# A cross-attention block and a memory head on one core: a second load for the rank constants, earlier scatters, and a new order of all steps

## The chip, the cores and the metric

The kernel runs on one core of a Trainium2 chip, as one program in which the five engines (PE = TensorE, DVE = VectorE, ACT = ScalarE, POOL = GpSimd, SP = SyncE, which here only issues DMAs) have streams of their own, tied by semaphores. The metric is the time of one execution in device microseconds. Lower is better.

## What is computed

The input is 2048 tokens (32 sequences of 64) of 256 numbers each, a context of 128 numbers for each token, a type for each token, and weights, all in float32. Layer 0 is an attention block with two experts, layer 1 a gated memory:

```
vm  = type[t] == 1 and type[t+1] == 1                 # which expert a token takes
q,k,v = split(where(vm, rms(x) @ v_qkv, rms(x) @ l_qkv))
ctx = causal attention of 16 heads of 16, rotary q and k
h1  = x + where(vm, ctx @ v_dense, ctx @ l_dense)
h2  = h1 + (cross attention of 16 heads of 8, q = rms(h1) @ cq_w, k,v = context @ ckv_w) @ cdense_w
h3  = h2 + where(vm, mlp(rms(h2); v_*), mlp(rms(h2); l_*))      # silu(gate) * up, then down; 688 wide
mem = context @ W_mem.T;  a = softmax(h3 . mem / 16) @ mem
out = rms(h3 + sigmoid([h3, a] @ W_gate + b) * a)
```

## The kernel before

Tokens go in 16 tiles of 128 (N_TILES), two tiles to a group, a tile being two sequences. A token needs one expert only. So the kernel sorts tokens by expert: the rows of tiles 4 to 15 are scattered by POOL into x_rows in HBM (x_sort), read back as sorted tiles (q_in on SP), multiplied with the weights of one expert, stored to qkv_rows (q_st) and gathered again in the order of tokens (get). Tiles 0 to 3 are multiplied with both experts' weights (N_BOTH = 4), so that attention can start before the sort is done. The MLP does the same with h2_rows and h3_rows (sort, m_in, m_out, h3_in), 17 tiles m = 0 to 16. Products with large weights are done as three products of high and low parts (split_product); wsplit makes these parts, hi on ACT and lo on DVE, from weights that SP loads through four stages (load_w).

The slot of each row comes from counts. route_t (L966) makes the expert's mask from the types; rank on PE (L1626) counts with the triangle C_UP and with ones; on DVE rank, rank2, rank3 (L1056 to L1066) turn the counts into slot_q for the rows of x, and rank4, rank5, rank6 into slot_i for the MLP. DVE's pos (L939) makes masks and the positions for the rope table. All of these read the constants cst: ident is loaded first (load_id), the rest in a second load (load_cst, 188.5 KB).

The order of all work is written out by hand in ORDER (L381): for each of ten sections (W0 to W7, MID, L1) and each engine a list of steps name:index. run (L605) calls them in that order, and every engine works strictly through its list, each step waiting for its semaphores. W0 and W1 hold the sort, the qkv products and the first two groups of attention; W2 to W7 a group of attention (tiles 2n, 2n+1) and two MLP tiles each; MID the rest of the MLP; L1 the memory layer. SP's list is a queue of DMA issues: an issue that waits holds all behind it. The attention of a tile is qkT, score_a, score, probT, pv, ctxT, dense, h1T, cproj, cscore_a, cscore, cprobT, cpv, cctxT, cdense; an MLP tile is miT, gu0 to gu2, hT0, hT1, down. x_sort (L1335) waits for rank, for the zeroed end of x_rows, and for all three loads of x rows (ld_xs, L1340).

## Time and profile before

| what | value |
|---|---|
| three runs | 463.79, 465.40, 465.65 us, median 465.4 |
| the profiled execution's own span | 474.5 us |
| PE (matmul) busy | 413.4 us, 87% |
| DVE busy | 353.4 us, 74% |
| ACT busy | 246.2 us, 52% |
| POOL busy | 130.4 us, 27% |
| DMA | 39.44 MB, mean 83 GB/s |

The span goes from the first to the last instruction of one profiled execution, and is longer than the runs without a profile. Busy shares are means over the span; a matmul's end is modelled. A wait is put down to the event that came last by the trace; "issue" and "remote" mean that the trace names no instruction of an engine here as releaser.

### The profile page before, as it was taken

How to read it: one execution, taken by the hardware profiler on the slowest of the kernel's cores; microseconds unless marked ns; L12 is line 12 of the kernel's file. 1: busy time of each engine (PE TensorE's matmuls, PEld its weight loads, DVE VectorE, ACT ScalarE, POOL GpSimd, SP SyncE). 2: the span in 40 equal slices, each digit the busy share in tenths (PEclk: the TensorE clock that was granted, in tenths of full speed). 3: DMA queues.
4: the chain of work that ended last, by engine and by line, in shares of the span. 5: the costliest groups of instructions: out<-in, count | busy, mean ns of one | idle time of the engine just before them, and what ended most of it. 6: DMA issues, size and time to landing. Idle time of an engine off the chain costs nothing. (4 is left out here: it accounts for less than half of the span.)

```text
span 474.5 us, 10882 instructions
## 1 busy us (share of the span) xinstructions
PE 413.4 (87%) x3844; PEld 329.4 (69%) x3844; DVE 353.4 (74%) x810; ACT 246.2 (52%) x707; POOL 130.4 (27%) x246
## 2 busy tenths in 40 slices
...
GB/s 229 248 79 79 134 78 187 247 207 181 156 24 35 99 44 60 15 32 82 44 57 57 25 101 46 2 90 12 168 12 1 68 22 12 57 77 57 33 79 88
DMA packets 27458, 39.44 MB, mean 83 GB/s; under 512 B 3984, under 2 KB 21520, under 8 KB 27408
## 3 DMA queue, kind: packets, MB, share of 16 engines
...
q14 instruction: 17, 0.14, 0.1%
HBM read 25.12 MB, written 13.63 MB: 82 GB/s over the span
## 5 line engine op out<-in xcount | busy, mean ns | idle before, releaser
L1158 DVE TENSOR_REDUCE mx<-xyz 128x8 f32<-128x512 f32 x64 | 43.7, 682 | 13.6 <-PE xyz L1515 12.1
L1542 PE MATMUL xyz<-cst,E 128*128 128x128 f32 x256 | 37.0, 282 | 12.5 <-ACT E L834 7.2
L1160 DVE TENSOR_TENSOR E<-xyz,mx 128x512 f32<-128x512 f32 x64 | 44.2, 691 | 2.2
L1542 PEld LDWEIGHTS xyz<-cst,E 128*128 128x128 f32 x256 | 28.4, 142 | 20.7 <-ACT E L834 11.9
L870 ACT ACTIVATE th<-b_ps,mrh 128x256 f32<-128x256 f32 (+1 forms) x45 | 20.1, 449 | 42.2 <-PE b_ps L1672 42.1
L1515 PE MATMUL xyz<-kT,qT 32*64 32x128 f32 (+1 forms) x768 | 35.1, 317 | 4.6 <-PE xyz L1515 4.0
L1669 PE MATMUL b_ps<-w_gu_hi,ms_hi 128*128 (+2 forms) x90 | 36.6, 407 | 1.9 <-DVE hid L1244 1.6
L1556 PEld LDWEIGHTS xyz<-vb,kT 128*64 128x64 f32 x1024 | 33.2, 143 | 5.3 <-issue 4.8
L1556 PE MATMUL xyz<-vb,kT 128*64 128x18 f32 (+1 forms) x1024 | 35.0, 223 | 1.2 <-DVE kT L1210 0.5
L1669 PE MATMUL b_ps<-w_gu_lo,ms_hi 128*128 (+2 forms) x90 | 33.4, 371 | 0.0
L261 POOL TENSOR_TENSOR qk<-E 128x256 f32<-128x256 f32 x16 | 14.0, 877 | 65.9 <-DVE E L1140 65.7
L1515 PEld LDWEIGHTS xyz<-kT,qT 32*64 32x64 f32 x768 | 19.1, 130 | 17.7 <-PE xyz L1515 9.5
L1383 POOL TENSOR_TENSOR mvar<-mss,pow_eps 128x1 f32<-128x1 f32 x17 | 3.2, 189 | 94.1 <-ACT m_sqr L850 88.7
L1423 PE MATMUL b_ps<-w_qkv_hi,xs_hi 128*128 (+2 forms) x68 | 25.5, 376 | 2.9 <-DVE xs_lo L1099 2.3
L801 ACT ACTIVATE E<-E 128x512 f32<-128x512 f32 x32 | 19.9, 629 | 15.7 <-DVE E L1160 14.2
L1423 PE MATMUL b_ps<-w_down_hi,hidT_hi 128*128 (+1 forms) x90 | 26.6, 295 | 0.2 <-DVE hidT_lo L1254 0.2
L1236 DVE SCALAR_TENSOR_TENSOR th<-th,b_ps 128x256 f32<-128x256 f32 (+1 forms) x45 | 17.4, 386 | 11.6 <-ACT th L870 11.1
L1672 PE MATMUL b_ps<-w_gu_hi,ms_lo 128*128 (+2 forms) x90 | 26.0, 370 | 0.0
...
L1424 PE MATMUL b_ps<-w_down_lo,hidT_hi 128*128 (+1 forms) x90 | 25.1, 279 | 0.0
L1425 PE MATMUL b_ps<-w_down_hi,hidT_lo 128*128 (+1 forms) x90 | 25.1, 279 | 0.0
L834 ACT ACTIVATE E<-E,rstd 128x512 f32<-128x512 f32 x32 | 22.0, 715 | 5.6 <-DVE E L1160 5.4
...
## 6 DMA issues: line engine op xcount, KB each, us to landing
...
```

Source lines behind the costliest of these rows:

```text
L834: act.activation(E[t][:, b * 512:(b + 1) * 512], E[t][:, b * 512:(b + 1) * 512], ACT.Exp, scale=rstd[:, 1, t:t + 1]).then_inc(S["cexp"], 1)
L870: act.activation(th[i % 2][:, 0:w], m_banks(m)[j % 2][:, 0:w], ACT.Tanh, scale=mrh[:, m % 2:m % 2 + 1]).then_inc(S["th_ready"], 1)
L1158: dve.tensor_reduce(mx[:, t, heads], s, AX.X, ALU.max).then_inc(max_ready, 1)
L1160: dve.tensor_tensor(E[t][:, b * 512:(b + 1) * 512].rearrange("p (h k) -> p h k", k=SEQ), s, mx[:, t, heads].unsqueeze(2).to_broadcast([P, ...
L1423: pe.matmul(o, sh, mh, start=start, stop=False)
L1424: pe.matmul(o, sh, ml, start=False, stop=False)
L1425: return pe.matmul(o, sl, mh, start=False, stop=stop)
L1515: last = pe.matmul(xy[t][q, hp, o:o + w], qT[t][rows, c, q], kT[t][rows, (2 * c + b) * w:(2 * c + b + 1) * w], start=not masked, stop=True ...
L1542: last = pe.transpose(xy[t][:, a // 4, (a % 4) * P:(a % 4 + 1) * P], E[t][:, a * P:(a + 1) * P], ident)
L1556: last = pe.matmul(yz[t][q, a, 0:2 * (hd + 1)], pT[t][:, k, q], vb[t][:, b, a, :, HD - hd:HD + 1], start=True, stop=True)
L1669: pe.matmul(o, ms[m % 2][0][:, c, :], weights(s, c), start=(c == 0 and s == 0), stop=False)
L1672: last = pe.matmul(o, ms[m % 2][1][:, c, :], weights(0, c), start=False, stop=(c == HC - 1))
```

## The change

Four things are changed, and the rest is names.

The constants are laid out anew: C_UP, C_NEXT, C_IOTA, C_THR and C_ROPE (179 columns) come first and are one load, load_rk, the second issue of SP; route_t and table wait for it and not for load_cst. The masks for PE (ident_h, ident_q, causal_h, block_h) leave pos and become a step masks, which DVE does behind the first rope; score_a waits for it. The copy of the counts moves behind the first compare of place_in_expert, and the memset of ones on POOL goes ahead of the loads of the positions. The three loads of x rows get a semaphore each, and x_sort waits for the one it needs; the semaphores of b_gate and w_norm become part of ld_wb, and the two of the zeroed rows become one.

```diff
-C_ID, C_H16, C_H8, C_CAUS, C_BLK, C_ROPE, C_IOTA, C_NEXT, C_UP, C_THR, C_END = np.cumsum(
-    [0, P, 2, 4, SEQ, P, 2 * HD, 1, 1, P, N_SLOT]).tolist()
+C_UP, C_NEXT, C_IOTA, C_THR, C_ROPE, C_ID, C_H16, C_H8, C_CAUS, C_BLK, C_END = np.cumsum(
+    [0, P, 1, 1, N_SLOT, 2 * HD, P, 2, 4, SEQ, P]).tolist()
...
+            def load_rk(n, t):
+                sp.dma_start(cst[:, 0:C_ID], d["consts"][:, 0:C_ID]).then_inc(S["ld_rk"], 16)
...
+                if k0 == 0:
+                    dve.wait_ge(S["rank_ps"], 1)
+                    dve.tensor_copy(tally[:, :, :, :].rearrange("p s a i -> p (s a i)"), B[1][:, 0:4 * N_TILES]).then_inc(S["tally_ready"], 1)
+                    dve.wait_ge(S["tally_ready"], 1)
...
-                    pool.wait_ge(S["ld_xs"], 16 * N_SORT // 4)
+                if i % 4 == 0:
+                    pool.wait_ge(S[f"ld_xs{i // 4}"], 16)
...
             def score_a(n, t):
                 pe.wait_ge(S["qT_ready"], tl(n, t))
-                if not first(n):
+                if first(n):
+                    pe.wait_ge(S["route_t_ready"], 3)
+                else:
                     pe.wait_ge(S["h2_ready"], tl(n, t) - 2)
```

The fourth thing is ORDER: the lists of all engines are new in nearly all sections. The beginning of W0 on SP and DVE, all of W0 on POOL, and PE and DVE in W3 stand here, and some places that the prediction names.

```diff
 W0 sp
-load_types:0 load_ln:0 load_id:0 q_in:0 q_in:1 load_cst:0 load_w:0 load_w:1 load_w:2 load_w:3
-load_xs:2 q_in:2 load_ca:0 load_zero:0 load_w:4 load_w:5 load_xs:3 q_in:3 load_xs:1 load_wa:0 load_w:7
-q_in:4 q_in:5 q_in:6 load_w:6 load_w:9 load_x:0
+load_types:0 load_rk:0 q_in:0 q_in:1 load_w:0 load_ln:0 load_cst:0 load_id:0 load_w:1 load_w:2
+load_w:3 load_zero:0 load_wa:0 q_in:2 load_w:4 load_xs:1 load_xs:2 load_xs:3 load_zero:1 q_in:3
+load_w:5 load_w:7 load_ca:0 load_w:6 load_x:0 q_in:4 q_in:5 q_in:6
 W0 dve
-route_t:0 pos:0 q_T:0 wsplit:0 wsplit:1 rank:0 table:0 wsplit:2 wsplit:3 q_out:0 rank2:0 q_T:1 rank3:0
-q_out:1 rope:0 q_T:2 q_out:2 q_out:3 rope:1 qkT:0 qkT:1 q_out:4 score:0 score:1 q_out:5 probT:0
-probT:1 q_T:3 pv:0 rank4:0 wsplit:4 pv:1 wsplit:5 q_out:6 ctxT:0 ...
+route_t:0 pos:0 rank:0 wsplit:0 rank2:0 wsplit:1 q_T:0 wsplit:2 wsplit:3 q_T:1 rank3:0 table:0
+q_out:0 q_out:1 q_T:2 rope:0 q_out:2 q_out:3 masks:0 rope:1 qkT:0 qkT:1 rank4:0 q_out:4 score:0
+score:1 q_out:5 probT:0 probT:1 wsplit:4 pv:0 q_T:3 wsplit:5 ctxT:0 q_out:6 pv:1 wsplit:6 dense:0 ...
 W0 pool
-q_sq:0 q_sq:1 x_sort:4 x_sort:5 x_sort:6 rope:0 x_sort:7 rope:1 q_sq:2 x_sort:8 x_sort:9 x_sort:10
-x_sort:11 x_sort:12 x_sort:13 x_sort:14 x_sort:15 q_sq:3 q_sq:4 q_sq:5 q_sq:6 dense:0 dense:1
+q_sq:0 q_sq:1 x_sort:4 x_sort:5 x_sort:6 rope:0 x_sort:7 x_sort:8 rope:1 x_sort:9 q_sq:2 x_sort:10
+x_sort:11 x_sort:12 x_sort:13 x_sort:14 x_sort:15 q_sq:3 q_sq:4 q_sq:5 q_sq:6 dense:0 dense:1
 W3 pe
-miT:2 qkT:7 score_a:6 score_a:7 score:6 gu0:2 score:7 gu1:2 gu2:2 probT:6 probT:7 hT0:2 hT1:2 pv:6
-pv:7 miT:3 ctxT:6 ctxT:7 down:2 dense:6 dense:7 h1T:6 gu0:3 h1T:7 cproj:6 cproj:7 cscore_a:6
-cscore_a:7 cscore:6 cscore:7 gu1:3 gu2:3 cprobT:6 cprobT:7 hT0:3 hT1:3 cpv:6 cpv:7 down:3 cctxT:6
-cctxT:7 qkT:8 cdense:6 cdense:7
+cdense:5 score_a:6 qkT:7 score:6 score_a:7 score:7 gu0:2 gu1:2 probT:6 probT:7 gu2:2 hT0:2 pv:6
+hT1:2 pv:7 ctxT:6 miT:3 down:2 dense:6 ctxT:7 gu0:3 dense:7 h1T:6 gu1:3 cproj:6 h1T:7 cscore_a:6
+cscore:6 gu2:3 cproj:7 hT0:3 cscore_a:7 cscore:7 hT1:3 cprobT:6 cprobT:7 cpv:6 cpv:7 down:3
+cctxT:6 cctxT:7 miT:4 qkT:8 cdense:6
 W3 dve
-qkT:6 qkT:7 miT:2 down:1 score:6 gu0:2 score:7 gu1:2 gu2:2 probT:6 probT:7 hT0:2 hT1:2 pv:6 pv:7
-ctxT:6 ctxT:7 miT:3 down:2 dense:6 dense:7 gu0:3 cscore:6 cscore:7 gu1:3 gu2:3 cprobT:6 cprobT:7 hT0:3
-hT1:3 rope:8 cpv:6 cpv:7 rope:9 cdense:6 cdense:7
+miT:2 down:1 cdense:5 qkT:7 score:6 score:7 gu0:2 gu1:2 probT:6 probT:7 gu2:2 pv:6 hT0:2 hT1:2
+pv:7 ctxT:6 miT:3 down:2 ctxT:7 dense:6 dense:7 gu0:3 gu1:3 cscore:6 gu2:3 cscore:7 hT0:3 cprobT:6
+hT1:3 cprobT:7 rope:8 cpv:6 cpv:7 rope:9 miT:4 cdense:6
 W6 pe, the cross attention
-cproj:12 cproj:13 cscore_a:12 cscore_a:13 cscore:12 cscore:13 gu0:9 gu1:9 cprobT:12 cprobT:13 gu2:9
+cproj:12 h1T:13 cscore_a:12 cscore:12 cproj:13 cscore_a:13 cscore:13 gu2:9 hT0:9 cprobT:12 cprobT:13
 W6, W7 sp
-m_in:8 load_x:12 load_ca:12 m_in:9 m_out:7 m_out:8 | m_in:10 m_out:9 load_x:14 load_ca:14 m_in:11 ...
+m_in:8 m_in:9 m_out:7 load_ca:12 m_in:10 load_ca:14 | load_x:12 load_x:14 load_cb:0 m_out:8 m_out:9 ...
```

In MID mem:1 moves up next to mem:0, ahead of down:12, and mem:7 moves behind the first two h3T in L1. In L1 gates, fuses and fins alternate more.

## Rows read from the trace of the kernel before

**Rows 1.** Busy us and count by stretch: PE, PEld, DVE, ACT, POOL; granted clock; DMA.

```profile
30.00:40.00 10.00, 6.47 (x90) 4.33 (x90) 5.82 (x9) 2.69 (x6) 7.26 (x10) 1.00 0.23 80
...
40.30:50.50 10.20, 8.01 (x74) 6.21 (x76) 6.96 (x15) 4.09 (x11) 1.81 (x4) 0.50 0.30 94
...
430.00:460.00 30.00, 30.00 (x168) 23.09 (x167) 20.43 (x68) 19.18 (x88) 13.63 (x26) 1.00 0.19 58
```

**Rows 2.** Waits of PE from 130 to 410 us: total, times, longest.

```profile
PE xyz L1542 <- ACT E L834: 5.3, 12, 1.1
...
PE xyz L1515 <- PE xyz L1515: 3.4, 5, 1.2
...
PE xyz L1591 <- DVE h L1188: 3.1, 4, 0.9
```

**Rows 3.** Timeline of DVE at the beginning: start, us, instruction, [idle before].

```profile
6.65 0.24 DVE L972 SCALAR_TENSOR_TENSOR route_t<-hot_t,cst 128x16 f32<-128x16 f32 x1 [4.04 <-DMA cst<-in_consts_dram]
...
7.13 0.23 DVE L942 CAST ident_h<-cst 128x128 bf16<-128x128 f32 x1
...
7.95 0.21 DVE L950 CAST late<-late 64x128 f32<-64x128 int32 x1
...
16.54 0.47 DVE L1116 TENSOR_SCALAR qkv<-xyz,q_part 128x256 f32<-128x256 f32 x1
...
21.60 0.17 DVE L1054 TENSOR_TENSOR slot_q<-rk 128x12 int32<-128x12 f32 x1
```

**Rows 4.** DMA issues: instruction, count, KB each, us to landing.

```profile
cst<-in_consts_dram SPq DMA_DIRECT2D x1, 188.5 KB, 3.5
...
cst<-in_consts_dram SPq DMA_DIRECT2D x1, 64.0 KB, 2.6
...
late<-in_pos_dram POOLq DMA_DIRECT2D x2, 16.0 KB, 2.9
```

**Rows 5.** Timeline of DVE from 22 to 50 us.

```profile
22.96 0.69 DVE L1138 TENSOR_TENSOR E<-qkv,rope 128x512 f32<-128x512 f32 x1
...
33.61 0.69 DVE L1158 TENSOR_REDUCE mx<-xyz 128x8 f32<-128x512 f32 x1 [2.69 <-PE xyz L1515]
...
46.80 0.43 DVE L990 TENSOR_TENSOR hid<-cst 128x256 f32<-128x256 f32 x1
...
49.54 0.69 DVE L1004 TENSOR_REDUCE rk<-hid 128x32 f32<-128x512 f32 x1
```

**Rows 6.** Timeline of POOL from 22 to 41 us.

```profile
22.06 1.09 POOL L1341 DMA_INDIRECT x_rows<-over_gu_hi,slot_q  x1 [10.00 <-DVE slot_q L1054]
...
26.85 1.46 POOL L1341 DMA_INDIRECT x_rows<-over_gu_hi,slot_q  x1 [0.28 <-POOL qk L261]
...
39.86 0.97 POOL L1341 DMA_INDIRECT x_rows<-over_gu_hi,slot_q  x1 [0.30 <-issue]
```

**Rows 7.** Timeline of all engines after 42 us, and of PE at 55 us.

```profile
42.28 0.80 SPq L624 DMA_DIRECT2D xq<-x_rows  x2
...
42.31 0.75 DVE L1120 SCALAR_TENSOR_TENSOR qkv<-b_ps,q_part,qkv 128x512 f32<-128x512 f32 x1 [2.38 <-remote]
...
42.31 1.09 ACT L806 ACTIVATE kT<-xyz 128x512 f32<-128x512 f32 x2 [1.72 <-remote]
...
55.07 0.41 PE L1461 MATMUL b_ps<-cst,xq 128*128 128x128 f32 x2
```

**Rows 8.** Groups of instructions of the page: busy, mean ns; idle before.

```profile
L1158 DVE TENSOR_REDUCE mx<-xyz 128x8 f32<-128x512 f32 x64 | 43.7, 682 | 13.6 <-PE xyz L1515 12.1
...
L1160 DVE TENSOR_TENSOR E<-xyz,mx 128x512 f32<-128x512 f32 x64 | 44.2, 691 | 2.2
...
L834 ACT ACTIVATE E<-E,rstd 128x512 f32<-128x512 f32 x32 | 22.0, 715 | 5.6 <-DVE E L1160 5.4
```

**Rows 9.** Timeline of all engines at the end of PE's work.

```profile
464.67 1.03 PE L1773 MATMUL b_ps<-w_gate,over_att 128*128 128x256 f32 x4
...
465.74 0.42 DVE L1283 TENSOR_TENSOR over_att<-b_ps,b_gate 128x256 f32<-128x256 f32 x1
```

More of the change, by code:

```diff
@@ L440, in xattn_kernel @@
[L440 to L441 removed]
+                    cctxT:3 m_sq:0 fold:0 miT:0 qkT:5 rope:4 rope:5 score:4 gu0:0 score:5 probT:4 probT:5 gu1:0 ctxT:4
+                    ctxT:5 gu2:0 h1T:4 m_sq:1 cproj:4 hT0:0 h1T:5 hT1:0 cproj:5 dense:4 miT:1 cscore:4 dense:5 gu0:1
+                    cprobT:4 cscore:5 gu1:1 cprobT:5 gu2:1 hT0:1 cctxT:4 hT1:1""",
@@ L446, in xattn_kernel @@
+                    cprobT:4 rope:6 cprobT:5 gu1:1 cpv:4 gu2:1 cpv:5 hT0:1 hT1:1 cdense:4 qkT:6 rope:7""",
                 pool="""
-                    rope:4 rope:5 m_sq:0 sort:2 sort:3 m_sq:1 get:6 get:7 dense:4 dense:5""",
+                    rope:4 rope:5 sort:2 get:6 m_sq:0 m_sq:1 sort:3 dense:4 get:7 dense:5""",
                 pe="""
-                    miT:0 cdense:3 qkT:4 qkT:5 score_a:4 score:4 score_a:5 score:5 gu0:0 gu1:0 probT:4 probT:5 gu2:0 pv:4
-                    pv:5 hT0:0 hT1:0 ctxT:4 ctxT:5 down:0 dense:4 dense:5 h1T:4 h1T:5 miT:1 cproj:4 cproj:5 cscore_a:4
@@ L453, in xattn_kernel @@
+                    cctxT:4 hT1:1 qkT:6 cdense:4 cctxT:5 down:1 miT:2""",
             )),
@@ L491, in xattn_kernel @@
+                    cscore:8 cscore_a:9 cscore:9 gu0:5 gu1:5 cprobT:8 cprobT:9 gu2:5 hT0:5 cpv:8 cpv:9 cctxT:8 hT1:5
+                    down:5 miT:6 cctxT:9 qkT:10""",
             )),
@@ L493, in xattn_kernel @@
                 sp="""
-                    m_in:6 m_out:4 load_x:10 m_in:7 load_ca:10 m_out:5 m_out:6""",
+                    m_out:4 load_x:10 m_in:6 load_ca:10 m_in:7 m_out:5 m_out:6""",
                 act="""
-                    m_sq:6 hT1:5 rope:10 cctxT:8 rope:11 cctxT:9 qkT:10 miT:6 qkT:11 gu0:6 m_sq:7 score:10 gu1:6 score:11
-                    probT:10 probT:11 gu2:6 hT0:6 hT1:6 ctxT:10 ctxT:11 h1T:10 miT:7 m_sq:8 cproj:10 dense:10 dense:11
-                    h1T:11 gu0:7 cproj:11 gu1:7 gu2:7 cscore:10 cscore:11 cprobT:10 cprobT:11 hT0:7 hT1:7 rope:12 cctxT:10
@@ L504, in xattn_kernel @@
                 pool="""
-                    sort:7 rope:10 rope:11 sort:8 sort:9 m_sq:6 m_sq:7 m_sq:8 dense:10 dense:11 get:12 get:13""",
+                    sort:7 rope:10 m_sq:6 rope:11 sort:8 dense:10 sort:9 dense:11 get:12 m_sq:7 get:13 rope:12""",
                 pe="""
-                    miT:6 cdense:9 qkT:11 score_a:10 score:10 gu0:6 score_a:11 score:11 gu1:6 gu2:6 probT:10 probT:11
-                    hT0:6 pv:10 pv:11 hT1:6 ctxT:10 ctxT:11 down:6 dense:10 dense:11 h1T:10 miT:7 cproj:10 h1T:11 gu0:7
@@ L530, in xattn_kernel @@
+                    dense:13 h1T:12 gu1:9 cproj:12 h1T:13 cscore_a:12 cscore:12 cproj:13 cscore_a:13 cscore:13 gu2:9
+                    hT0:9 cprobT:12 cprobT:13 cpv:12 cpv:13 cctxT:12 hT1:9 cdense:12 qkT:14 down:9 miT:10 score_a:14""",
             )),
```

287 lines of the change are left out of this document (143 added, 144 removed).

## The prediction, made before the change was run

> **What bounds the kernel now.** I read the busy times by stretch first. PE is the bound from the middle on: it is busy in all 30.00 us of 430 to 460 [rows 1]. At the beginning nothing is: between 30 and 40 us PE works 6.47 us of 10 and DVE 5.82, and then from 40.3 to 50.5 PE's granted clock is 0.50, so the work there runs at the lower of the two clock levels (1.2 GHz) right behind a stretch in which PE had idled [rows 1]. The waits of PE between 130 and 410 us come next. The longest are the transposes of the cross-attention probabilities (cprobT, L1542) behind ACT's exponentials, 5.3 us in 12 waits, the strips of scores behind their own first half, 3.4 us, and the transposes of h1 (h1T, L1591) behind DVE's additions, 3.1 us [rows 2]. Most is waited a little at a time. So there are two places in which a new order can give time: the idle beginning, and these small waits; the last stage has none to give.
>
> The profiled span is 474.5 us, and the trace shows nothing outside it. The three runs without a profile have a median of 465.4 us, 0.981 of the span, so I make the sum on the span and scale it with that.
>
> **The rank chain.** Scattering rows needs the slots that DVE computes from the token types. Today that chain starts when the constants land, at 6.65, and slot_q is ready at 21.60 + 0.17 = 21.8 us [rows 3]. The constants (188.5 KB) take 3.5 us to land and are the sixth issue; the new load of the rank constants (179 columns, 89.5 KB) is the second, at about 1.2 us, and should take between the 2.6 us of the 64 KB load and these 3.5 us [rows 4], so route_t can be had by 3.8 to 4.7 us. That is not what comes next on DVE, though: pos:0 stays ahead of rank:0 and waits for the positions, which POOL asks for after one more memset than now; two issues by about 2.6 us and 2.9 us to land [rows 4] give some 5.5 us. The beginning therefore moves by 1.2 us and not by 2.9. Out of the chain go the masks (7.13 to 7.95, about 0.8 us) and q_out:0 (0.47 us) [rows 3]; the table's copy goes too, for little. Sum 1.2 + 0.8 + 0.5 = 2.5 us: slot_q near 19.3. The four weight splits stay in the chain, and PE's first products now follow rank2; that puts them back by about 2 us, while the second row of products no longer waits for ACT's q_out. I count the two as even, with 1.3 us sooner and 0.5 us later as ends for DVE's first rope, which starts at 22.96 today [rows 5]. The masks then cost their 0.8 us between rope:0 and rope:1, and are wanted by score_a only, behind it.
>
> **The scatters.** POOL issues the first at 22.06 and the last of twelve at 39.86, each 0.97 us and 0.30 us of issue [rows 6]. Nine of them now stand ahead of q_sq:2 instead of four, but two rope additions stand between, and these wait for DVE; q_sq:2 itself now waits for ACT behind qkT:1. Six issues (6 x 1.27 = 7.6 us) remain behind it instead of eight (10.2 us); with q_sq:2 between 0 and 1.3 us later, the last scatter comes 1.3 to 2.6 us sooner. I take 1.9. Who waits for it? SP's q_in:4 does, at 42.28; but PE reads those rows at 55.07 only, without an idle time ahead of it [rows 7]. On PE's path the scatter is thus hidden, save for one thing: DVE and ACT both stand still until 42.31, for 2.4 and 1.7 us, and the trace names nothing of this kernel as releaser [rows 7]; SP goes on at the same moment. The two waits end with the last scatter, and I let them move with it: -1.9 us on the path (0 if the coincidence is one, -2.4 if they vanish). The split of the semaphore of the row loads (ld_xs1 to ld_xs3) only lets the first scatter go before the last rows are in, which is inside this.
>
> One of the scatters' issues took 1.46 us beside DVE's work, while the first, beside it too, took 1.09 and the last 0.97 [rows 6]. Were all twelve like that one, the scatters would end 12 x (1.46 - 0.97) = 5.9 us later, which is the fourth rival. (The Trainium skill has a rule for that: SBUF — State Buffer, "SBUF: two separate sides", says that the descriptors of a DMA issued by POOL are written over ports that DVE can lock, so that such a DMA starves beside DVE's work. The trace bears it out in that one row at most.)
>
> **The second ranking.** rank4 (46.80 to 49.54 + 0.69 = 50.2, so 3.4 us of DVE) goes ahead of the first scores, where DVE today waits 2.69 us for PE [rows 5]. If qkT:1 ends as today (within the 1.3 and 0.5 us above), 3.4 us of rank4 and one q_out put the first maximum where it is now, at 33.61. Its cover is the wait for PE's scores; without it the cost would be up to 3.4 us. Where it leaves, DVE stood beside products of PE at the low clock, so that nothing ended on it directly; what is gained is that the following splits, whose reads PE and ACT need later, move up. Ends 0 and -3.4; I take -1.0, nearer to 0, as PE and not DVE was the busier there (8.01 us of 10.2) [rows 1].
>
> **The clock.** PE will still idle in front of the scores, which DVE now delays rather than hurries, so I forecast that the clock falls again, worth 0. If it stayed up, the 8.01 us of PE work between 40.3 and 50.5 would need about half; since PE has idle time in it for DVE, at most 3 us would come back. (The Trainium skill, TensorE: Matmul & The Clock Gate, "What's actually happening": an idle array is gated to half rate, and activity releases it. The trace agrees, 0.50 after the idle stretch.)
>
> **The steady part.** The new PE order staggers the two tiles of a group: in W2 to W7 something stands between dense of a tile and h1T (hT0 and cproj, gu, down). All of the 3.1 us of these waits can go [rows 2]: -3.1, the other end being 0. The same stagger pulls the second tile's cross scores behind its own cproj and often behind half of the MLP, and leaves less work between them and the transposes. One tile's cross softmax is 2 x (0.682 + 0.691) us on DVE and 0.715 us for the last exponential, 3.5 us [rows 8]. In W3 and W6 (hT1, or gu2 and hT0, then cprobT of the first tile) about 1.5 to 2.5 us of that is uncovered, in W4 1.5 us, in W5 and W7 about 0.9, in W2 little: some 7.8 us where 5.3 us are waited now: +2.5, between -5.3 (all covered) and +7 (each second tile uncovered for 2.0 us). The waits of the score strips stay (score_a and score still neighbours in W2, W4, W5, W6). Queues: on SP load_x:12 goes behind load_ca:14, which waits for ctxT:13, but PE has hT1, down, miT and dense ahead of DVE's use of it; POOL's sort and m_sq steps change places while POOL is mostly idle; the merged semaphores (six loads of ld_wb, dram_zero 32) wait for loads issued tens of us before. I cost all three at 0.
>
> **The last stage.** PE's final gate ends at 464.67 + 1.03, and DVE takes it at 465.74, at once [rows 9]. Nothing is backed up on DVE there, so the smoother order of gates and fuses gives 0; mem:1 earlier and mem:7 later exchange PE work between a wait for DMA and the full stretch: 0, with +1 and -1 as ends.
>
> **Sum.** -1.9 - 1.0 - 3.1 + 2.5 + 0 = -3.5 us: span 471.0, times 0.981 = 462.0 us, 0.7% under the median.
>
> **Rivals.**
> 1. The scatter is hidden anyway and the pause at 42.3 is not its doing; rank4 gives nothing: only -3.1 + 2.5 = -0.6, 464.8 us. For it: PE reads the rows 13 us later [rows 7]. Against: DVE, ACT and SP going on together.
> 2. The new sequence does what an order can: half of PE's waits from 130 to 410 go (the list sums to about 20 us, of which the three above are 11.8 [rows 2]), and the clock stays up. -1.9 - 1.0 - 10.2 - 3.0 = -16.1, 449.6 us if all of it comes, some 455 if two thirds do; I take 455. For it: DVE is free for much of this. Against: PE is busy for over 9 of 10 us in most stretches already.
> 3. Slower: the staggered tiles leave cprobT of the second tile bare. From about 10 us on in that one wait (today 5.3) it eats all that the h1T waits and the beginning give. With the whole 3.5 us bare instead of 0.9 in W1, W3, W4 and W6, +10.4, against -1.9 - 1.0 - 3.1: +4.4, 469.7 us. For it: in W1 and W3 two or three short steps stand between. Against: MLP steps can slip in where hid is ready.
> 4. All scatters, now beside DVE's splits and ropes, take 1.46 us each: 5.9 - 2.5 = 3.4 us later instead of 1.9 sooner, and the pause with them: -3.5 + 1.9 + 3.4 = +1.8 at first, and 3.4 more if q_T:4, now needed sooner, waits: up to +5.2, 470.5 us.
>
> **How the numbers follow.** My forecast has 0.38 (own range 458.5 to 466), rivals 0.18, 0.22, 0.17 and 0.05. A measurement can tell about 0.5%, 2.3 us: below 463.1 is faster, above 467.7 slower. Faster: 0.27 of the forecast's 0.38, 0.03 of the first, all 0.22 of the second, 0.52. Same: 0.10 of the forecast, 0.13 of the first, 0.03 of the third, 0.26. Slower: 0.14 of the third, 0.05 of the fourth, 0.03 of the rest, 0.22. The range goes from 452.5, which leaves the best part of the second out, to 470, which leaves the worst of the third and fourth.
>
> **What would show it.** Slot_q near 19 us, the first scatter right behind it, the last issue near 38; rank4 inside the stretch before the first L1158, that one within 1 us of 33.6; no wait named L1591 <- DVE h of over 1 us in sum between 130 and 410, and L1542 <- ACT E L834 at 7 to 9 us. The prediction is wrong if that last sum goes past 10 us, if the clock holds through 40 to 50 us, if the pause of DVE and ACT doesn't follow the last scatter, or if the last stage has PE idle.

## The result, and the profile after

The changed kernel is a little slower: 467.36 us median of 20 runs (463.46 to 471.60) against 464.84 of 20 runs of the kernel before, ratio 1.0051 [1.0028, 1.0073]. A second comparison on another chip gave 1.0064 [1.0025, 1.0103]. The forecast was a gain of 0.7%, 462.0 us; the time lies inside the predicted range, on the wrong side of no change. Ratios leave disturbed runs out, so one may differ a little from the quotient of two medians.

The profiled execution of the changed kernel took 469.21 us, its span is 467.2. The kernel before, profiled a second time (e1), has a span of 459.5, 15 us less than the execution on which the prediction rests. A span is not longer than an execution's time as a rule: in e1 and all the later profiles it is about 2 us shorter (459.5 for 461.62 here), so the 474.5 us point to one long execution, and not to what a profile adds. In what follows "before" in a fence is this second profile. Line numbers: before's L1158, L1160, L1515, L1542, L1591, L1725, L834 are L1167, L1169, L1524, L1553, L1602, L1736, L840 in the changed kernel; the experiments built from the changed kernel have other numbers again (its L1169 is L1075 there, its L1736 L1642).

The page of the changed kernel, groups that answer to [rows 8] (busy, mean ns, idle before and what ended most of it):

```profile
L1167 DVE TENSOR_REDUCE mx<-xyz 128x8 f32<-128x512 f32 x64 | 43.8, 684 | 7.2 <-PE xyz L1524 6.8
L1169 DVE TENSOR_TENSOR E<-xyz,mx 128x512 f32<-128x512 f32 x64 | 44.3, 692 | 2.2
...
L840 ACT ACTIVATE E<-E,rstd 128x512 f32<-128x512 f32 x32 | 22.4, 718 | 7.5 <-DVE E L1169 7.5
```

The instructions cost what they cost; the 7.2 us of idle ahead of L1167 look like a gain of 6.4 us on the 13.6 of [rows 8], but the second profile of before has 6.8 there. That part of the first profile was its own.

**The beginning.** The timeline of the changed kernel, DVE and then POOL:

```profile
18.35 0.17 DVE L1066 TENSOR_TENSOR slot_q<-rk 128x12 int32<-128x12 f32 x1
...
27.94 1.41 DVE L267 TENSOR_TENSOR kT<-xyz,cst 128x256 f32<-128x256 f32 x4
29.26 0.42 DVE L998 TENSOR_TENSOR hid<-cst 128x256 f32<-128x256 f32 x1
...
32.99 0.68 DVE L1167 TENSOR_REDUCE mx<-xyz 128x8 f32<-128x512 f32 x1
...
18.82 1.09 POOL L1350 DMA_INDIRECT x_rows<-over_gu_hi,slot_q  x1 [2.06 <-DMA h_rows<-m_sqr]
...
25.81 2.59 POOL L1350 DMA_INDIRECT x_rows<-over_gu_hi,slot_q  x1 [0.30 <-issue]
...
38.74 0.97 POOL L1350 DMA_INDIRECT x_rows<-over_gu_hi,slot_q  x1 [0.30 <-issue]
```

Slot_q is ready at 18.5 (forecast 19.3), rank4 runs from 29.26 on, right behind qkT:1 (L267), and the first maximum comes at 32.99, with no wait ahead of it and within 1 us of [rows 5]; the last scatter is issued at 38.74 (forecast near 38). One scatter took 2.59 us, none of the others more than 1.10. All this is as ordered. The same stretch of before (e1), DVE and then POOL:

```profile
28.16 1.41 DVE L267 TENSOR_TENSOR kT<-xyz,cst 128x256 f32<-128x256 f32 x4
...
31.34 0.69 DVE L1158 TENSOR_REDUCE mx<-xyz 128x8 f32<-128x512 f32 x1 [0.75 <-PE xyz L1515]
...
39.97 0.42 DVE L1176 TENSOR_TENSOR att<-xyz,rec 128x256 f32<-128x256 f32 x1
40.31 0.42 DVE L990 TENSOR_TENSOR hid<-cst 128x256 f32<-128x256 f32 x1
...
39.52 0.97 POOL L1341 DMA_INDIRECT x_rows<-over_gu_hi,slot_q  x1 [0.30 <-issue]
```

Here the last scatter is issued at 39.52, and DVE goes straight on. The pause of 2.4 us in [rows 7] isn't in this execution, so there was nothing to be gained by an earlier last scatter. The wait for the scores, which was to cover rank4, is 0.75 us here and not the 2.69 us of [rows 5]: the first maximum of e1 comes at 31.34, so that against this profile rank4 puts it back by 1.65 us, though the changed kernel's DVE ends qkT:1 0.2 us sooner (27.94 + 1.41 against 28.16 + 1.41). Nor does its clock fall there; the stretches that answer to [rows 1] (busy us of PE, PEld, DVE, ACT, POOL, granted clock), before (e1) and then changed:

```profile
40.00:50.00 10.00, 7.26 (x70) 5.70 (x69) 8.85 (x22) 3.52 (x12) 2.64 (x6) 1.00 0.51 157
```

```profile
40.00:50.00 10.00, 9.85 (x111) 8.84 (x112) 9.63 (x27) 7.07 (x21) 2.84 (x6) 1.00 0.46 137
```

What does differ is where PE's first products start. Timeline of PE, before (e1) and changed:

```profile
11.34 0.56 PE L1423 MATMUL xyz<-w_qkv_hi,xs_hi 128*128 128x256 f32 x1
```

```profile
14.04 0.79 PE L1432 MATMUL xyz<-w_qkv_hi,xs_hi 128*128 128x512 f32 x1 [4.55 <-DVE xs_lo L1108]
```

They come 2.7 us later (DVE's first rope does not: it starts at 21.83 in the changed kernel and at 22.62 in e1): rank, rank2 and a second weight split stand on DVE ahead of q_T:0, whose low part PE waits for. By the last addition of the first group (cdense:1 on DVE) the changed kernel is 2.5 us behind, 79.44 + 0.42 = 79.86 against 76.60 + 0.75 = 77.35:

```profile
76.60 0.75 DVE L1219 TENSOR_TENSOR h<-xyz,h 128x256 f32<-128x256 f32 x2
```

```profile
79.44 0.42 DVE L1228 TENSOR_TENSOR h<-xyz,h 128x256 f32<-128x256 f32 x1
```

By that mark DVE has worked 69.89 us in the changed kernel and 67.57 us in e1. So nearly all of the 2.5 us is work that the new order does ahead of the mark and the old one behind it.

**The steady part.** Waits of PE from 130 to 395 us (in total, times, longest), before (e1) and changed, to be read against [rows 2]:

```profile
PE xyz L1542 <- ACT E L834: 5.4, 12, 1.1
PE xyz L1591 <- DVE h L1188: 3.1, 4, 0.9
...
PE xyz L1542 <- ACT E L801: 0.6, 3, 0.2
```

```profile
PE xyz L1553 <- ACT E L840: 2.7, 5, 1.0
PE xyz L1553 <- ACT E L807: 1.8, 6, 0.8
PE xyz L1524 <- ACT qT L834: 1.5, 4, 0.4
```

The waits for h1 are gone. Those of cprobT (behind ACT's L834, now L840) have not grown to 7.8 us but fallen to 2.7. Those of probT, the transposes of the self-attention (L801, now L807), have grown from 0.6 to 1.8, and the scores wait 1.5. All waits of the list together fall from 14.8 to 8.9 us. Yet one of the five, of 0.96 us at 195.89 with 0.32 behind it, has this after it (windows of the changed kernel):

```profile
196.00:198.50 2.50, 2.18 (x44) 1.77 (x45) 2.50 (x6) 1.57 (x4) 0.00 (x0) 1.00 0.34 105
198.50:202.00 3.50, 3.50 (x44) 3.46 (x41) 3.40 (x11) 0.15 (x2) 0.89 (x1) 0.51 0.00 0
202.00:205.40 3.40, 3.40 (x17) 3.40 (x17) 0.66 (x2) 0.45 (x2) 0.88 (x1) 0.50 0.03 5
205.40:208.00 2.60, 2.60 (x30) 1.82 (x28) 2.17 (x7) 1.62 (x6) 0.53 (x1) 1.00 0.01 3
```

For 6.8 us PE is busy without a gap, at a granted clock of 0.50, 1.2 GHz instead of 2.4. The tail of W6 has another such stretch from 318 us on.

**The seam.** The memory layer starts with rows that POOL gathers from h3_rows once the last MLP tile is stored. First transposes of such rows on PE (h3T:0, and h3T:1 in e1), before (e1) and changed, and the windows around it in the changed kernel:

```profile
400.63 0.44 PE L1725 MATMUL xyz<-cst,over_gu_hi 128*128 128x128 f32 x2 [1.23 <-DMA over_gu_hi<-h_rows,slot_i]
401.97 0.44 PE L1725 MATMUL xyz<-cst,over_gu_hi 128*128 128x128 f32 x2 [0.90 <-DMA over_gu_hi<-h_rows,slot_i]
```

```profile
406.34 0.44 PE L1736 MATMUL xyz<-cst,over_gu_hi 128*128 128x128 f32 x2 [3.01 <-DMA over_gu_hi<-h_rows,slot_i]
...
402.00:406.00 4.00, 1.33 (x12) 1.14 (x10) 0.00 (x0) 1.20 (x2) 1.97 (x2) 1.00 0.19 54
406.00:413.60 7.60, 5.95 (x26) 4.91 (x27) 1.03 (x4) 2.17 (x8) 3.79 (x4) 0.55 0.30 86
```

The two steps mem:1 and mem:7 that covered the wait stand elsewhere now, the first wait is 1.8 us longer (0.9 us longer than both waits of e1 together, and in one piece), and the clock falls behind it. From the last down to the last gate, both on DVE, before takes 451.11 - 395.21 = 55.90 us and the changed kernel 459.17 - 400.46 = 58.71:

```profile
394.79 0.42 DVE L1261 TENSOR_TENSOR xm<-b_ps,xm 128x256 f32<-128x256 f32 x1 [1.05 <-PE b_ps L1425]
...
450.69 0.42 DVE L1283 TENSOR_TENSOR over_att<-b_ps,b_gate 128x256 f32<-128x256 f32 x1
```

```profile
400.04 0.42 DVE L1270 TENSOR_TENSOR xm<-b_ps,xm 128x256 f32<-128x256 f32 x1 [1.05 <-PE b_ps L1434]
...
458.76 0.41 DVE L1291 TENSOR_TENSOR over_att<-b_ps,b_gate 128x256 f32<-128x256 f32 x1
```

### The profile page after: what moved, and what is told of

Read it like the earlier page. It is cut to its first block, busy times and chain, and to the rows that moved or that the text cites. A ratio compares the mean times of both kernels' runs of the same rounds, so it can differ in the third digit from the quotient of the medians.

```text
span 467.2 us, 10884 instructions
## 1 busy us (share of the span) xinstructions
PE 418.0 (89%) x3844; PEld 332.7 (71%) x3844; DVE 357.0 (76%) x810; ACT 246.6 (53%) x707; POOL 136.1 (29%) x246
## 4 chain that ended last, share of the span: by engine, by line
PE 71%; DVE 17%; ACT 4%; issue 3%; DMA 3%; POOL 0%; POOLq 0%; ACTq 0%; DVEq 0%; SPq 0%
PE xyz L1524 7%; PE b_ps L1680 6%; PE xyz L1567 6%; PE b_ps L1432 5%; PE b_ps L1434 4%; PE b_ps L1433 4%; PE xyz L1553 4%; DVE E L1169 4%; DVE mx L1167 4%; PE b_ps L1683 3%; PE xyz L1432 3%; PE xyz L1433 3%; PE xyz L1434 3%; PE xyz L1784 2%; PE xyz L1782 2%
## 5 line engine op out<-in xcount | busy, mean ns | idle before, releaser
L1167 DVE TENSOR_REDUCE mx<-xyz 128x8 f32<-128x512 f32 x64 | 43.8, 684 | 7.2 <-PE xyz L1524 6.8
L1169 DVE TENSOR_TENSOR E<-xyz,mx 128x512 f32<-128x512 f32 x64 | 44.3, 692 | 2.2
L1524 PE MATMUL xyz<-kT,qT 32*64 32x128 f32 (+1 forms) x768 | 41.2, 320 | 5.1 <-ACT qT L834 2.3
L1553 PE MATMUL xyz<-cst,E 128*128 128x128 f32 x256 | 36.5, 278 | 8.9 <-ACT E L840 5.2
L1553 PEld LDWEIGHTS xyz<-cst,E 128*128 128x128 f32 x256 | 28.3, 140 | 17.3 <-ACT E L840 9.1
L1524 PEld LDWEIGHTS xyz<-kT,qT 32*64 32x64 f32 x768 | 19.6, 130 | 21.6 <-PE xyz L1524 11.0
L1432 PE MATMUL b_ps<-w_down_hi,hidT_hi 128*128 (+1 forms) x90 | 27.7, 308 | 0.3 <-DVE hidT_lo L1263 0.3
L1433 PE MATMUL b_ps<-w_down_lo,hidT_hi 128*128 (+1 forms) x90 | 26.3, 293 | 0.0
L1434 PE MATMUL b_ps<-w_down_hi,hidT_lo 128*128 (+1 forms) x90 | 26.3, 292 | 0.0
L840 ACT ACTIVATE E<-E,rstd 128x512 f32<-128x512 f32 x32 | 22.4, 718 | 7.5 <-DVE E L1169 7.5
L1404 POOL DMA_INDIRECT h_rows<-h,slot_i x16 | 16.7, 1045 | 27.9 <-DVE h L1228 25.6
L807 ACT ACTIVATE E<-E 128x512 f32<-128x512 f32 x32 | 19.1, 626 | 10.8 <-DVE E L1169 10.7
```

The lines of the kernel that those rows point to most:

```text
L840: act.activation(E[t][:, b * 512:(b + 1) * 512], E[t][:, b * 512:(b + 1) * 512], ACT.Exp, scale=rstd[:, 1, t:t + 1]).then_inc(S["cexp"], 1)
L1167: dve.tensor_reduce(mx[:, t, heads], s, AX.X, ALU.max).then_inc(max_ready, 1)
L1169: dve.tensor_tensor(E[t][:, b * 512:(b + 1) * 512].rearrange("p (h k) -> p h k", k=SEQ), s, mx[:, t, heads].unsqueeze(2).to_broadcast([P, ...
L1432: pe.matmul(o, sh, mh, start=start, stop=False)
L1433: pe.matmul(o, sh, ml, start=False, stop=False)
L1434: return pe.matmul(o, sl, mh, start=False, stop=stop)
```

## The experiments

Each execution comes with a mean granted clock c over its span s; 2 x (1 - c) x s is then about the time at the lower level, as the trace counts it (it gives 1.00 to the first 14.5 us of e1 too, though the first products there come at half the later pace). "Clock" in this table is the mean of c over the executions that the ratio compares; the kernel before had 0.989 in all four comparisons, some 10 us at the lower level, of which its profile (e1) has the last 4.6 of the span.

| run | ratio to before | clock |
|---|---|---|
| e1 before, again | 0.9992 [0.9963, 1.0022] | 0.9889 |
| e2 constants only | 1.0046 [1.0015, 1.0078] | 0.9884 |
| e3 W0, W1 before, rest changed | 1.0201 [1.0140, 1.0262] | 0.9766 |
| e4 W0 to W2 changed, rest before | 0.9992 [0.9962, 1.0023] | 0.9894 |
| e5 changed, again | 1.0064 [1.0025, 1.0103] | 0.9839 |
| e6 mem steps back | 1.0045 [1.0013, 1.0076] | 0.9858 |
| e7 W3 and W6 before | 1.0048 [1.0019, 1.0077] | 0.9882 |
| e8 first products sooner | 1.0015 [0.9984, 1.0045] | 0.9812 |
| e9 both edits (e6 and e8) | 1.0002 [0.9972, 1.0032] | 0.9813 |
| e10 changed, seam filled | 1.0029 [0.9998, 1.0060] | 0.9870 |
| e11 both edits, three places filled | 0.9955 [0.9931, 0.9980] | 0.9916 |
| e12 first products sooner, MID and L1 before | 1.0002 [0.9965, 1.0039] | 0.9819 |
| e13 both edits, W3 and W6 filled | 0.9963 [0.9944, 0.9982] | 0.9888 |
| e14 both edits, seam filled | 0.9987 [0.9954, 1.0021] | 0.9860 |
| e15 as e12, W3 and W6 filled | 0.9963 [0.9936, 0.9990] | 0.9873 |

Each of these runs left a profile. Together with the two of the comparison they show where the clock fell; "new" is the order of the changed kernel there, "old" that of the kernel before, "filled" means with useless work in PE's waits (e10 and later).

| place | clock falls in |
|---|---|
| seam, new | 5 of 5 profiles (changed, e3, e5, e7, e8) |
| seam, mem steps back | 1 of 3 (e9; not e6, e13) |
| seam, filled | 0 of 3 (e10, e11, e14) |
| seam, old end | 2 of 6 (before, e4; not e1, e2, e12, e15) |
| tail of W3, new | 5 of 9 (changed, e5, e9, e12, e14) |
| tail of W3, filled | 0 of 3 (e11, e13, e15) |
| tail of W6, new | 8 of 9 (all but e9) |
| tail of W6, filled | 2 of 3 (e11, e15) |
| tails of W3 and W6, old | 0 of 5 |

**e1, the kernel before again.** No edit.

> The kernel before, unchanged, for the ratio 1.000 and for a second profile of it, since the first one (span 474.5 us) was about 10 us longer than its runs without a profile. Theory A (the new order leaves TensorE bare in the cross attention, and stretches at the low clock level follow there): this profile shows a span of 462 to 466 us, a mean granted clock of 0.985 or more, and fewer or shorter stretches below 1.00 between 190 and 420 us than the three of the changed kernel (198.55 to 205.38, 318.02 to 321.43, 406.77 to 413.59). Theory B (the changed kernel loses in its beginning, where the first products start later): the same span, but the stretches at the low level are as many as in the changed kernel, and the beginning up to the first scores is shorter than there.

The span is 459.5, under the 462 to 466 of both theories, and its clock stays at 1.00 from 14.5 us to the last 4.6. Its beginning is the shorter one (first maximum at 31.34, in the changed kernel at 32.99). So both theories keep a part: the loss has a place in the beginning, and low stretches that this execution lacks.

**e2, the load alone.**

```diff
 W0 sp
-load_types:0 load_ln:0 load_id:0 q_in:0 ...
+load_types:0 load_rk:0 load_ln:0 load_id:0 q_in:0 ...
 W0 dve
-... q_out:1 rope:0 q_T:2 q_out:2 ...
+... q_out:1 rope:0 masks:0 q_T:2 q_out:2 ...
```

> The second load for the rank constants, the masks as a step of their own, the split semaphores, all with the order of the kernel before (the new load is the second issue, the masks stand behind the first rope). Theory A: 0.998 to 1.002, since the chain of ranks is hidden behind the first weights and rows. Theory B: the same. My prediction's step on the scatters (the pause of VectorE and ScalarE at 40 to 42 us follows the last scatter): 0.996 to 0.998, as the chain begins 1.2 us sooner.

Slower than all three said. Timeline of DVE, e2, and of PE:

```profile
3.59 0.23 DVE L886 SCALAR_TENSOR_TENSOR route_t<-hot_t,cst 128x16 f32<-128x16 f32 x1 [0.95 <-DMA cst<-in_consts_dram]
...
21.47 0.17 DVE L972 TENSOR_TENSOR slot_q<-rk 128x12 int32<-128x12 f32 x1
...
27.00 0.47 PE L1338 MATMUL b_ps<-w_qkv_hi,xs_hi 128*128 128x512 f32 x1 [1.87 <-DVE xs_lo L1014]
```

The constants are in 3 us sooner than in [rows 3], and slot_q is ready when it always was: between them DVE works off the same list, with the splits and q_T:0 in it. The earlier load by itself moves nothing here; the changed kernel has its earlier slot_q from the order on DVE. And the masks, here ahead of q_T:2, put back its xs_lo, for which PE waits 1.87 us (the product that starts at 27.00 starts at 25.09 in e1). The changed kernel has the masks behind q_T:2 and hides them. No run moves the masks alone, so that they are the loss of e2 is argued from this wait; its clock is that of the kernel before.

**e3 and e4, the two halves of the order.** Both are spliced from the two kernels' lists, each step once.

```diff
 e3: ORDER = before (W0, W1, as in e2) + changed (W2 to L1)
 e4: ORDER = changed (W0 to W2) + before (W3 to L1)
```

> Sections W0 and W1 in the order of the kernel before, W2 to L1 in the order of the changed kernel. Theory A: slower than before, 1.005 to 1.010 (all of the loss, and the gain of the new beginning is missing). Theory B: 0.995 to 1.000 (the new body gains, without the new beginning that costs). My prediction's terms for the steady part alone (-3.1 + 2.5 us): 0.999.

> Sections W0 to W2 in the order of the changed kernel, W3 to L1 in the order of the kernel before. Theory A: faster than before, 0.992 to 0.998. Theory B: slower, 1.004 to 1.008. My prediction's terms for the beginning (-1.9 - 1.0 us): 0.994.

All expectations missed. e4 shows that W0 to W2 of the changed kernel, taken together, are worth nothing in either direction, within 0.3%: what is late at cdense:1 is got back in W1 and W2 (down:1 on DVE ends at 165.94 in the changed kernel and at 166.68 in e1). e3 is by far the slowest and has the lowest clock, some 22 us at the lower level. It has the masks' wait of e2 and the long seam; how its splice lets the clock fall so often was not followed further, and its ratio is not used as a measure of the new body.

**e5, the changed kernel again.** No edit.

> The changed kernel, unchanged, on the chip of the next three, for its ratio and the granted clock of each execution. Theory A (the loss is time at the low clock level, behind stretches in which TensorE waits: the seam between the MLP and the memory layer, and the transposes of probabilities in W3 and W6): ratio 1.003 to 1.007, mean granted clock mostly 0.975 to 0.985 where the kernel before has 0.985 to 0.995, and executions of one granted clock within 1 us of the kernel before. Theory B (its beginning, with first products 2.7 us later): 1.005, with 2 to 3 us between the two kernels at one granted clock.

The ratio holds. At one time at the lower level the two kernels are about 1 us apart, as theory A has it and not the 2 to 3 us of theory B. The clock is 0.984 against 0.989: 15.0 us at the lower level against 10.3. Within one kernel, executions with more time at the lower level are longer by 0.2 to 0.35 us for each such us (lines through the executions of e1, e2, e4, e5 and e8; over all runs they go from 0.0 in e11, whose clock hardly varies, to 0.4). So by these lines the 4.7 us more cost 0.9 to 1.6 us of the 3.0. The profiles give a price of about 0.4 (below), and so 1.9.

**e6, the two mem steps back.**

```diff
 MID pe
-... hT0:12 mem:0 hT1:12 mem:1 down:12 ... down:16 mem:2 ...
+... hT0:12 mem:0 hT1:12 down:12 ... down:16 mem:1 mem:2 ...
 MID, L1 pe
-... mem:6 h3T:0 mscore:0 h3T:1 mscore:1 mem:7 h3T:2 ...
+... mem:6 mem:7 h3T:0 mscore:0 h3T:1 mscore:1 h3T:2 ...
 MID act
-... hT0:16 mem:1 hT1:16 mem:2 ...
+... hT0:16 hT1:16 mem:1 mem:2 ...
```

> The changed kernel with two steps moved back to where the kernel before has them: mem:1 behind the last down, mem:7 ahead of h3T:0 (on TensorE; on ScalarE mem:1 ahead of mem:2). Theory A: the wait for the gathered rows falls from 3.0 to 1.2 to 1.7 us, the clock holds there, and of the 2.8 us that the stretch from the last down to the last gate takes longer in the changed kernel 2 to 3 go: ratio to the kernel before 0.998 to 1.001. Theory B: no change from the changed kernel, 1.004 to 1.006. My prediction's step (the two moves exchange work between a wait and the full stretch, 0): 1.005.

Timeline of PE at the seam, e6:

```profile
402.81 0.44 PE L1642 MATMUL xyz<-cst,over_gu_hi 128*128 128x128 f32 x2 [1.97 <-DMA over_gu_hi<-h_rows,slot_i]
```

The wait is 1.97 us, the clock holds in this execution, and the stretch from the last down to the last gate takes 453.30 - 396.64 = 56.66 us, 2.05 less. The ratio falls by 0.002 only: it misses theory A's range and lies in theory B's, next to the 1.005 of the prediction's own step. The intervals of e5 and e6 overlap, so whether these two steps alone help isn't settled by the ratios.

**e7, W3 and W6 in the old order.**

```diff
 ORDER = changed (W0 to W2) + before (W3) + changed (W4, W5) + before (W6) + changed (W7 to L1)
```

> The changed kernel with sections W3 and W6 on all engines in the order of the kernel before. Theory A: the stretches at the low level from 198 and 318 us go in most executions, 1.5 to 5 us, and up to 1.5 us of waits for h1 come back: 0.997 to 1.003. Theory B: no change, 1.004 to 1.007. My prediction's terms: the waits of h1T come back and those of cprobT go, 0 in sum: 1.005.

Theory A's ratio is missed: the clock rises to 0.988 as it has it, but the ratio stays, as theory B and the prediction's own terms had it. The executions at a clock of 0.988 or more average 464.3 us of span, those of the changed kernel 462.3: these lists cost at the full clock what the clock gives back, be it by the old order of W3 and W6 or by the four splices; the run does not tell them apart. It tells that an order without the low stretches is no gain by itself.

**e8, the first products sooner.**

```diff
 W0 sp
-load_types:0 load_rk:0 q_in:0 q_in:1 load_w:0 load_ln:0 load_cst:0 load_id:0 load_w:1 ...
+load_types:0 load_rk:0 load_id:0 q_in:0 q_in:1 load_w:0 load_ln:0 load_cst:0 load_w:1 ...
 W0 dve
-... rank:0 wsplit:0 rank2:0 wsplit:1 q_T:0 wsplit:2 ...
+... rank:0 wsplit:0 q_T:0 wsplit:1 rank2:0 wsplit:2 ...
```

> The changed kernel with the identity loaded right behind the rank constants, and on VectorE q_T:0 ahead of wsplit:1 and rank2 behind it: the first products start some 2 us sooner, slot_q is ready when it was. Theory A: the first scores move by less than 1 us, as VectorE and not TensorE sets them: 1.003 to 1.007. Theory B: 2 to 3 us go: 0.998 to 1.001.

Just past theory B's range and below theory A's: 1.0015 after 1.0064, 2.3 us, with intervals that overlap. The first product starts at 10.22, 3.8 us sooner than in the changed kernel, and what hangs on it follows: the first maximum comes at 30.7 to 32.2 us in the seven profiles with this edit (e8, e9, e11 to e15) and at 32.6 to 34.2 in the six with the beginning of the changed kernel. So the scatters' chain and the first products compete for DVE, and the products are the ones that PE needs. The 2.3 us come back although the clock is lower than in e5.

**e9, both edits.** The diffs of e6 and e8 together.

> The changed kernel with both edits: mem:1 and mem:7 back, and first products sooner. Theory AB (the new order gains in its steady sections, and loses at the seam, at the beginning and by the clock; the losses are separate): the two effects add, some 2 and 2.8 us, so 0.993 to 0.998 to the kernel before. Rival (each edit only moved where the clock falls by chance, and the gains don't add): 1.000 to 1.003.

The number is the rival's. The clock, 0.981, is the lowest of the four kernels compared there: some 17 us at the lower level. What the two edits gain seems to be taken back by the clock, and the next two test that.

**e10, the seam filled, nothing else changed.**

```diff
 def h3T_(n, t):
+    if i == 0:
+        for _ in range(13):
+            pe.matmul(L[0][:, 0:P], ident, ident, start=True, stop=True)
     pe.wait_ge(S[f"ld_h3{i % N_IN}"], 16 * (i // N_IN) + 16)
```

(The wait for mem_ready stands ahead of the products.)

> The changed kernel with 13 useless products of the identity on TensorE (128x128x128, some 2.9 us, into a bank that h3T:0 overwrites) between mem:6 and its wait for the first gathered rows: TensorE works where it stood, nothing else changes. Theory A (the clock falls because TensorE stood idle): the wait for the rows goes and so does the stretch at 0.50 behind it; the stretch from the last down to the last gate takes 55.5 to 57 us instead of 58.7; ratio 1.001 to 1.004, mean granted clock up by 0.004 to 0.007. Rival (the clock falls by chance or with the load, whatever TensorE did before): the mean clock as in the changed kernel, ratio 1.004 to 1.008.

Timeline of PE, e10:

```profile
402.16 3.07 PE L1642 MATMUL xyz<-cst 128*128 128x128 f32 x26
405.06 0.38 PE L1645 MATMUL xyz<-cst,over_gu_hi 128*128 128x128 f32 x2
```

3.07 us of useless work stand where the wait was, the rows are there when it ends, and the clock holds: 0.38 us for a pair of transposes right behind the gap that takes 0.44 in the changed kernel, and 0.38 for the next pair (at 406.49), which takes 0.63 there. The last down and the last gate, both on DVE:

```profile
399.04 0.42 DVE L1176 TENSOR_TENSOR xm<-b_ps,xm 128x256 f32<-128x256 f32 x1 [1.05 <-PE b_ps L1340]
...
455.04 0.41 DVE L1197 TENSOR_TENSOR over_att<-b_ps,b_gate 128x256 f32<-128x256 f32 x1
```

From the one to the other e10 takes 455.45 - 399.46 = 55.99 us, 2.7 less than the changed kernel and what the kernel before takes (55.90), although the gap is as long as it was. It is no single case: the stretch takes 58.4 to 58.7 us in the three profiles with 6.8 us at the lower level there (changed, e5, e8) and 55.9 to 56.4 us in the three with the seam filled (e10, e11, e14). So the wait itself costs next to nothing here; the clock that falls behind it costs the 2.7 us, and it fell because PE stood idle: with the new seam in five profiles of five, with the seam filled in none of three. In the times this shows less: the mean clock rises by 0.003 only, less than theory A had, and the ratio is in theory A's range, but its interval overlaps that of e5. (The Trainium skill, TensorE: Matmul & The Clock Gate, "What's actually happening", says that an idle array is throttled and activity releases it; this pair of runs agrees.)

**e11, both edits and three places filled.** As e10 with 8 products at the seam, and in cprobT:

```diff
 def cprobT(n, t):
+    for _ in range({6: 4, 7: 1, 12: 2, 13: 1}.get(index(n, t), 0)):
+        pe.matmul(Z[t][:, 0:P], ident, ident, start=True, stop=True)
     turn_probs(n, t, S["cexp"], S["cpT_psx"], S["cpT_psy"])
```

> Both edits, and useless products of the identity in three places where TensorE waits: 8 between mem:6 or mem:7 and the first gathered rows, 4 and 1 ahead of the cprobT of W3, 2 and 1 ahead of those of W6. Theory A: fewer and shorter stretches at the low level than with both edits alone, mean clock 0.988 or more: 0.989 to 0.995. Rival (the products delay the transposes and the clock is not theirs to hold): 0.998 to 1.003.

461.40 us against 463.91 of the kernel before, just past theory A's range, and faster than the changed kernel by more: this version beats both, by 0.45% and, through e5, some 1%. Its 12 executions lie between 460.05 and 463.21, those of e9 between 460.40 and 466.66: the slower half is gone. Windows of e11, the tail of W3 and then that of W6:

```profile
190.00:200.00 10.00, 8.90 (x128) 7.62 (x121) 9.34 (x21) 5.14 (x12) 2.69 (x4) 1.00 0.13 41
200.00:210.00 10.00, 9.64 (x108) 7.08 (x107) 9.36 (x20) 6.47 (x18) 3.89 (x6) 1.00 0.37 117
...
312.50:315.90 3.40, 3.40 (x14) 2.77 (x15) 2.74 (x8) 2.18 (x7) 0.00 (x0) 0.52 0.00 0
```

In W3 the clock holds. In W6 the three useless products did not keep it up: it fell for 3.4 us, as in the changed kernel.

**e12, the end in the old order.** The edit of e8, and MID and L1 of the kernel before.

> First products sooner, and all of MID and L1 in the order of the kernel before instead of the two steps of mem alone. Theory AB: as both edits or up to 0.8 us less (0.991 to 0.998), since that stretch took 55.9 us in the kernel before and 56.7 with the two steps moved. Rival (the new order of the last stage is worth something in itself): 0.999 to 1.002.

1.0002 with a clock of 0.982. So the new order of W0 to W7 with its beginning mended is even with the old one although it spends some 6 us more at the lower level. The number is that of the rival, which takes the new order of the last stage to be worth something; but e9, with that new order, has the same 1.0002.

**e13 to e15, which place carries the clock.** e13 has the products in cprobT alone, e14 those at the seam alone, e15 those in cprobT on top of e12.

> Both edits with useless products ahead of the cprobT of W3 and W6 alone (4 and 1, 2 and 1), none at the seam. If the loss by the clock is mostly that of the cross attention: 0.995 to 0.998 and a mean clock of 0.988 to 0.991; if it is mostly that of the seam: 0.999 to 1.002 and 0.981 to 0.984.

> Both edits with the 8 useless products at the seam alone. If the loss by the clock is mostly that of the seam: 0.995 to 0.998 and a mean clock of 0.988 to 0.991; if it is mostly that of the cross attention in W3 and W6: 0.998 to 1.001 and 0.982 to 0.986.

> First products sooner, MID and L1 in the order of the kernel before, and the useless products ahead of the cprobT of W3 and W6. If the cross attention carries the loss by the clock: 0.990 to 0.995; if the seam does: 0.998 to 1.001.

With the tails of W3 and W6 filled the ratio goes from 1.0002 to 0.9963, both over e9 and over e12, and the clock from 0.981 to 0.989; with the seam alone to 0.9987 and 0.986, which can't be told from e9. e15 misses its range by a little. The cross attention carries more of the loss by the clock, the seam some. Within the cross attention the profiles point to W3, as the fall in W6 stays in two of three; W3 and W6 were not filled one at a time. The gain of e13 over e9 and that of e15 over e12 come from comparisons on two chips; that of e11 over e9 was measured side by side.

## Why the prediction was wrong, step by step

| step | predicted, us | shown |
|---|---|---|
| rank chain, scatters | slot_q 19.3, last scatter near 38 | 18.5 and 38.74: right |
| pause of DVE and ACT | -1.9 | 0: not in the second profile of before |
| first products | even | 2.7 us later, the first rope 0.8 us sooner: even; an order some 2.3 us better exists (e8) |
| rank4 ahead of the scores | -1.0 | its cover is 0.75 us and not 2.69; the first maximum comes 1.65 us later; W0 to W2 together 0 (e4) |
| waits of h1T | -3.1 | gone |
| waits of cprobT | +2.5 | 5.4 to 2.7 us, so -2.7 |
| waits of probT and the scores | 0 | 0.6 to 1.8 us, and 1.5 us: +2.7 |
| start to the end of the steady part, at the full clock | -3.5 | about +0.6 |
| last stage, seam, at the full clock | 0, 1 either way | +0.1 (e10) |
| clock | 0 | 10.3 to 15.0 us at the lower level: 0.9 to 1.9 us |

**The baseline.** The first step that failed is the one that took all durations from one execution whose span was 2% over the runs, and corrected that by a factor. What made it long were features of its own. 6.6 of the 15 us lie ahead of cdense:1 (83.97 against 77.35 us), where it has the pause whose releaser the trace calls remote and the clock that fell at 40 us [rows 1, 7]; 5.7 lie between there and down:11, where it has the waits of the score strips, 3.4 us [rows 2], that e1 lacks; 2.7 lie in the last stage, where its clock fell for 3.4 us and that of e1 holds. I priced the first as an effect of the scatters because three engines went on together; e1 has the same scatters, 0.3 us earlier, and no pause. What the pause was stays open.

**The first products and rank4.** "I count the two as even" set 2 us of delay against a wait for ACT's q_out (1.6 us, and in e1 it is there and in the changed kernel gone). That came out: the third row of products starts at 24.35 against 25.09 us, and the first rope is within the ends that were given. What failed behind it is rank4: "Its cover is the wait for PE's scores." In e1 that wait is 0.75 us, so rank4 stands bare for 1.65 us. That e4 shows 0 for W0 to W2 together says that this is got back later, and no run puts rank4 back, so what it costs in the end stays open. e8 gets some 2.3 us by starting the products sooner than either kernel does; by which of its two moves, the identity's load or q_T:0, was not separated.

**The steady part.** That waits of h1T vanish was right. The waits of cprobT were mis-sized with the wrong sign: I counted the work that the new order leaves between scores and transposes, and not that the stagger also lets the first tile's softmax start sooner (a reason argued from the lists; no run tests it). Of the 5.8 us of waits that went in these two lines, not all shows: 2.7 us came in front of the scores and of probT, which the prediction left out. From the last addition of the first group (cdense:1) to down:11, both on DVE, before takes 354.99 - 77.35 = 277.6 us. The changed kernel takes 280.3 with 10.2 us of it at the lower level, e9 278.6 with 6.8, e6 277.3 with 3.4, and e13 276.3 with none (useless products included). A line through the first three comes down to about 275.7 at the full clock, 1.9 less than before; e8, e10, e12 and e14, with the same lists there, lie within 0.4 us of it. But the marks don't part equal work, as DVE does 2.3 us more of it ahead of the first one. From the start to down:11 the changed kernel takes 79.9 + 275.7 = 355.6 us at the full clock, and e1 355.0: +0.6, where -3.5 was forecast.

**The clock.** I looked for its fall only in the one place where the first profile had it, and there it held. The step that failed is that I priced waits by their length alone. A wait of 0.96 us in W3 is followed by 6.8 us of work at half speed, and fewer waits in sum (2.7 for 5.4 us) went with more time at the lower level. That idle time is the cause, e10, e11 and e13 show: useless work in its place takes 0.35 to 0.47% of the time away (in e10 alone not clear of noise), and at the seam the clock falls with the gap and holds with the gap filled in all eight profiles. Two things stay open: no run sets such products where PE does not wait, to see what a mere shift does, and in W6 the clock fell in two profiles of three in spite of them. (The Trainium skill, TensorE: Matmul & The Clock Gate, "HAM oscillation — how this bites in real kernels", tells of a kernel whose waits for DMA let the clock fall again and again, and mends it in the order of the loops. The seam agrees, with 3.01 us of such a wait; in W3 the waits are shorter and for ACT, with small transposes between them, and the same followed.)

**The last stage.** "mem:1 earlier and mem:7 later exchange PE work between a wait for DMA and the full stretch: 0, with +1 and -1 as ends." The two steps were the cover of the wait for the gathered rows. At the full clock the step is right: 55.99 us in e10 for 55.90. It failed in that it left the clock out: the longer wait costs next to nothing as long as the clock holds, and the fall behind it the 2.7 us between the profiles of the changed kernel and e10. In the times of e6, e10 and e14 the seam is worth 0.1 to 0.4%, none of it clear of noise.

**The rivals.** The third gave the right sign for a wrong reason: cprobT was not laid bare. (Its sum also takes 0.9 us as bare now in W3, W4 and W6, for which the steady part has 1.5 to 2.5.) The fourth's starving scatters: one took 2.59 us (1.19 to 2.59 in other profiles with this order, always the fifth), beside DVE, and as the last scatter was not late nothing came of it. (The Trainium skill, SBUF — State Buffer, "SBUF: two separate sides", allows for such a wait; one issue of twelve, 2.59 us for 0.97 to 1.10, is as it would have it, but no run shows that DVE was the reason.)

The sum at the full clock, as the profiles show it: +0.6 (start to down:11), +0.1 (MID, 40.33 for 40.22 us from down:11 to down:16), +0.1 (last stage): +0.8. The lines through the executions of e5 agree: at 5 us of the lower level the changed kernel has a span of 461.6 us and the one before 461.0. On top of that it runs longer at the lower level, 15.0 us for 10.3, which costs 0.9 to 1.9 us, at 0.2 to 0.35 us per us by the lines and 0.4 by the profiles. Together 1.4 to 2.7 us, for the 2.4 and 3.0 that were measured. So the forecast gain of 3.5 us isn't there even at the full clock, and the larger part of the loss is the clock; this is an estimate, as the two parts were not measured apart. It is not the only way out either: e8 takes 2.3 us back in the beginning.
